# Slot attention of layer 1: conv taps read the projections in PSUM, gates come from Sigmoid, and w is normalised and turned at another place

## The diff under test

ScalarE no longer copies a projection to SBUF: the first tap and VectorE's three other taps read PSUM where the matmuls left it, so the projections sit in other banks and are issued at other places (w first, then k, q and v). The decay gates are a Sigmoid read straight from PSUM, and the output gate is copied from PSUM and then put through Sigmoid. The sum of squares of w comes from a Square on ScalarE and eight matmuls with a column of ones; w is transposed at the end of the mixing. ScalarE copies `pairs`, which VectorE did before, and the order of the front and tail on all three engines is new. The diff, cut to its core:

```diff
-    ORDER = (K, W, Q, V)
-    IN_BANK = (6, 4, 6, 0)
+    ORDER = (W, K, Q, V)
+    IN_BANK = (2, 6, 2, 0)
+    FIRST_IN_BANK = (2, 6, 4, 0)
+    GATE_BANK = 6
+    SUMS_BANK = 2
     EPS = 1e-5
...
-w_tok = q_in[:, :, :].rearrange("p h t -> p (h t)").rearrange("p (u m) -> p u m", u=U)
+w_sq = g_temp[:, :, :].rearrange("p u n -> p (u n)").rearrange("p (h t) -> p h t", h=HG)
...
         def levels(n, ahead):
...
                 pe.wait_ge(pairs_ready, n + 1)
-                project(2, n + 1, 2)
+                project(0, n + 1)
...
+                if ahead and l in (NL - 1, NL - 2):
+                    pe.wait_ge(state_ready, 2 * n + 2)
+                    project(1, n + 1, (NL - 1 - l,))
                 if l >= 2:
...
         def softmax(n, ahead):
-            pe.wait_ge(heads.out_loaded, 32 * (n // B) + 32)
-            pe.wait_ge(state_ready, 2 * n + 2)
-            for h in range(HG):
-                last = nc.tensor.matmul(c.psum[:, 6 + h // 2, (h % 2) * T:(h % 2 + 1) * T],
-                                        w_gate[:, h * P:(h + 1) * P],
-                                        gate_T[:, :], start=True, stop=True)
-            last.then_inc(gate_done, 1)
-            for half in range(2):
+            def turn_scores(half):
                 pe.wait_ge(sT_ready, 2 * n + half + 1)
...
                 last.then_inc(s_turned, 1)
-            for half in range(2):
-                if ahead:
-                    project(3, n + 1, 0, (half,))
-                if half == 0:
-                    pe.wait_ge(gate_exp, n + 1)
+            def turn_weights(half):
                 pe.wait_ge(a_ready, 2 * n + half + 1)
...
+            if ahead:
+                pe.wait_ge(conv_step, convolved(0, n + 1))
+                project(2, n + 1, (0,))
+            turn_scores(0)
+            turn_scores(1)
+            if ahead:
+                project(2, n + 1, (1,))
+                pe.wait_ge(conv_step, convolved(1, n + 1))
+            pe.wait_ge(heads.out_loaded, 32 * (n // B) + 32)
+            pe.wait_ge(state_ready, 2 * n + 2)
+            for h in range(HG):
+                last = nc.tensor.matmul(c.psum[:, GATE_BANK + h // 2, (h % 2) * T:(h % 2 + 1) * T],
+                                        w_gate[:, h * P:(h + 1) * P],
+                                        gate_T[:, :], start=True, stop=True)
+            last.then_inc(gate_done, 1)
+            if ahead:
+                project(3, n + 1, (0,))
+            pe.wait_ge(gate_copied, n + 1)
+            turn_weights(0)
+            if ahead:
+                project(3, n + 1, (1,))
+            turn_weights(1)
...
         def mixing(n, ahead):
-            ahead2 = n + 2 < STEPS
-            if ahead:
-                pe.wait_ge(pre_ready, 4 * n + 8)
...
-                        last = nc.tensor.matmul(bank_of(r, l % 2), lefts[:, l, r, :],
+                        last = nc.tensor.matmul(bank_of(r, 5 - l % 2), lefts[:, l, r, :],
                                                 right_pair(aT[:, half * HG, :], r % 2 * P, BANK_KIND, l),
...
                     last.then_inc(mix_done, 1)
-                if l == 1 and ahead:
-                    pe.wait_ge(pre_ready, 4 * n + 7)
+                if l == 0 and ahead:
                     decay_logits(n + 1)
-                if ahead2 and l in (1, 3):
-                    project(0, n + 2, 6, (l // 2,))
+            if ahead:
+                turn_w(n + 1)
             pe.wait_ge(mix_kept, NL * n + NL)
...
+        def turn_w(m):
+            pe.wait_ge(w_squared, m + 1)
+            pe.wait_ge(conv_step, convolved(2, m))
+            for i in range(U):
+                h = i // HG * 2 + i % 2
+                last = nc.tensor.matmul(c.psum[:, SUMS_BANK, i:i + 1], w_sq[:, h, place_of(h, i // 2 % 2)],
+                                        c.ones[:, 0:1], start=True, stop=True)
+            last.then_inc(w_summed, 1)
+            pe.wait_ge(gates_ready, 4 * m + 4)
+            for i in range(U):
+                last = nc.tensor.transpose(bank_of(i, 6), chunk(W, i), c.ident)
+            last.then_inc(w_turned, 1)
...
                 pe.wait_ge(silu_done, 4 * m + 3)
-                if ahead2:
-                    pe.wait_ge(pre_ready, 4 * (m + 1) + 1)
-                for i in range(U):
-                    last = nc.tensor.transpose(bank_of(i, 6), chunk(W, i), c.ident)
-                last.then_inc(w_turned, 1)
-                pe.wait_ge(g_ready, m + 1)
+                pe.wait_ge(eps_added, m + 1)
                 for i in range(U):
...
                 last.then_inc(pairs_done, 1)
-                if n is None:
-                    pe.wait_ge(w_copied, m + 1)
-                    project(1, m + 1, 6)
-                pe.wait_ge(silu_done, 4 * m + 4)
-                for i in range(U):
-                    last = nc.tensor.transpose(bank_of(i, 0), chunk(V, i), c.ident)
-                last.then_inc(v_turned, 1)
-            if ahead2 and n is not None:
-                pe.wait_ge(w_copied, m + 1)
-                project(1, m + 1, 6)
-            if m is not None and n is not None:
-                turn_k(m)
-            if n is not None:
-                turn_output(0)
-                turn_output(1)
-            if m is not None:
                 pe.wait_ge(bw_ready, m + 1)
-                if ahead2:
-                    pe.wait_ge(pre_ready, 4 * (m + 1) + 2)
                 for i in range(U):
...
                 last.then_inc(bw_turned, 1)
-                if n is None:
-                    turn_k(m)
+                pe.wait_ge(silu_done, 4 * m + 4)
+                for i in range(U):
+                    last = nc.tensor.transpose(bank_of(i, 0), chunk(V, i), c.ident)
+                last.then_inc(v_turned, 1)
+                turn_k(m)
             if n is not None:
+                turn_output(0)
+                turn_output(1)
                 output(0)
...
     def _(act):
...
         def first_tap(p, m):
-            w = ORDER[p]
-            act.wait_ge(pre_ready, 4 * m + p + 1)
+            w, bank = ORDER[p], in_bank(p, m)
+            act.wait_ge(projected, 4 * m + p + 1)
             for h in range(HG):
-                last = nc.scalar.activation(conv_in(w)[:, h, :], pre[:, p % 2, h, PAD:PAD + T], ACT.Copy,
+                last = nc.scalar.activation(act_in[:, w, h, :],
+                                            c.psum[:, bank + h // 2, (h % 2) * T:(h % 2 + 1) * T], ACT.Copy,
                                             scale=conv_all[:, min(w, V), m * HG + h, TAPS - 1:TAPS])
             last.then_inc(first_tap_done, 1)
+        def square_w(m):
+            act.wait_ge(silu_done, 4 * m + 1)
+            nc.scalar.activation(w_sq, act_in[:, W, :, :], ACT.Square).then_inc(w_squared, 1)
+        def w_rnorm_of(m):
+            act.wait_ge(eps_added, m + 1)
+            nc.scalar.activation(sums[:, :], sums[:, :], ACT.Ln).then_inc(log_done, 1)
+            act.wait_ge(log_done, m + 1)
+            nc.scalar.activation(sums[:, :], sums[:, :], ACT.Exp, scale=-0.5).then_inc(w_rnorm, 1)
...
             nc.scalar.activation(state_v[:, :, :], c.banks(6, 1, P), ACT.Copy).then_inc(state_ready, 1)
+            if ahead:
+                first_tap(0, n + 1)
             take_lefts(5)
-            if ahead:
-                act.wait_ge(w_turned, n + 1)
-                first_tap(1, n + 1)
             take_lefts(4)
             if ahead:
-                take(2, n + 1, 2)
+                first_tap(1, n + 1)
             take_lefts(3)
-            if ahead:
-                act.wait_ge(bw_ready, n + 1)
-                first_tap(2, n + 1)
             take_lefts(2)
...
         def softmax(n, ahead):
-            act.wait_ge(gate_done, n + 1)
-            for h in range(HG):
-                last = nc.scalar.activation(gate[:, h, :],
-                                            c.psum[:, 6 + h // 2, (h % 2) * T:(h % 2 + 1) * T],
-                                            ACT.Exp, bias=minus_bias_all[:, n * HG + h:n * HG + h + 1], scale=-1.0)
-            last.then_inc(gate_exp, 1)
+            if ahead:
+                act.wait_ge(s_state_done, n + 1)
+                first_tap(2, n + 1)
             for half in range(2):
...
                 last.then_inc(a_ready, 1)
+                if half == 0:
+                    act.wait_ge(gate_done, n + 1)
+                    nc.scalar.activation(gate[:, :, :], c.banks(GATE_BANK, 2, T), ACT.Copy).then_inc(gate_copied, 1)
             for half in range(2):
...
             if ahead:
-                take(3, n + 1, 0)
                 first_tap(3, n + 1)
...
         def gates(m):
...
-            nc.scalar.activation(firsts[:, 0:2, :, 0], steps[:, 0:2, 1:P + 1], ACT.Exp).then_inc(gates_ready, 1)
...
-            nc.scalar.activation(g_temp[:, :, :], c.banks(2, 2, P), ACT.Abs).then_inc(g_abs, 1)
...
-            nc.scalar.activation(g_temp[:, :, :], g_temp[:, :, :], ACT.Exp, scale=-1.0).then_inc(g_abs, 1)
...
```

(193 more changed lines are left out.)

39 lines of the change are left out of this document (10 added, 29 removed).

## The computation

```python
def short_conv(x, w):                       # 4 taps along time, causal
    xp = jnp.pad(x, ((0, 0), (K - 1, 0), (0, 0)))
    return silu(sum(xp[:, i:i + t] * w[:, i] for i in range(K)))
q = short_conv(h @ Wq, cq); k = short_conv(h @ Wk, ck)
v = short_conv(h @ Wv, cv); w = short_conv(h @ Ww, cv)
g = jax.nn.log_sigmoid(h @ Wf1 @ Wf2)
beta = jax.nn.sigmoid(h @ Wb)
w = w * lax.rsqrt(jnp.sum(w * w, axis=-1, keepdims=True) + 1e-6)      # per head
def step(carry, xs):                        # over the tokens
    Sk, Sv = carry
    gt = jnp.exp(g_t); bw = b_t[:, :, None] * w_t
    Sk = Sk * gt[:, :, None, :] + k_t[..., :, None] * bw[:, :, None, :]
    Sv = Sv * gt[..., None] + bw[..., None] * v_t[:, :, None, :]
    a = softmax(einsum('bhd,bhdm->bhm', q_t, Sk) * SCALE)
    return (Sk, Sv), einsum('bhm,bhmd->bhd', a, Sv)
gate = h @ Wg1 @ Wg2 + bg2
o = o * lax.rsqrt(jnp.mean(o * o, axis=-1, keepdims=True) + 1e-5) * norm_w * jax.nn.sigmoid(gate)
return o.reshape(b, t, -1) @ Wo
```

## The kernel as it stood

| what | before |
|---|---|
| time, median of 3 runs | 781.21 us (777.92 to 782.94) |
| the profiled execution, its own time | 787.17 us |
| its span on the slowest core (6) | 785.1 us |
| spans of the 8 cores | 767.4 to 785.1 us |
| busy over the span: PE, DVE, ACT, POOL | 82%, 58%, 48%, 7% |
| DVE busy from the first levels to the end of the second mixing (430.0 to 568.6 us) | 121.3 of 138.6 us |
| DVE busy, end of mixing to masks (490.3 to 504.8 us) | 11.4 of 14.5 us |
| DVE busy, levels (520.6 to 541.6 us) | 18.5 of 21.0 us |
| DVE busy, mixing (549.6 to 568.7 us) | 17.5 of 19.1 us |
| half a projection on PE (8 matmuls of 256 columns) | 1.89 us |
| `first_tap`, 4 heads on ACT | 1.70 us |
| copy of two PSUM banks on ACT | 1.02 us |
| table load on ACT | 1.28 us |

### Its profile

One profiled execution on the slowest core, in us unless ns is written; L12 is line 12 of the kernel. 1 busy time (PEld: TensorE's weight loads), 2 busy tenths in 40 slices (PEclk: granted clock), 3 DMA queues, 4 the chain that ended last, 5 costly groups with the idle time before them and its releaser, 6 DMA issues. The chain is left out here.

```text
span 785.1 us, 10144 instructions; the slowest of 8 cores (767.4 to 785.1 us)
## 1 busy us (share of the span) xinstructions
PE 643.8 (82%) x3724; PEld 562.4 (72%) x3724; DVE 459.0 (58%) x1014; ACT 378.6 (48%) x922; POOL 56.2 (7%) x42
## 2 busy tenths in 40 slices
PE   3789998998978975977988787967796767775997
PEld 2558987997977974766777676956695656764776
DVE  1574646746745232122097889898989898475231
ACT  1555574574483352031285548554755574343420
POOL 1100010010001002000000300030003000300000
PEclk9979999999999998877587778999999989879899
DMA  7730300300001002400258101030000000000400
GB/s 179 232 95 1 94 1 28 94 1 28 2 2 27 2 1 43 156 1 0 19 134 217 47 3 39 11 111 22 20 13 28 1 1 13 30 0 6 148 0 14
DMA packets 40381, 36.56 MB, mean 47 GB/s; under 512 B 15321, under 2 KB 30508, under 8 KB 40332
## 3 DMA queue, kind: packets, MB, share of 16 engines
q1 hardware_dynamic: 40332, 35.91, 16.6%
HBM read 35.65 MB, written 0.26 MB: 46 GB/s over the span
## 5 line engine op out<-in xcount | busy, mean ns | idle before, releaser
L2482 DVE SCALAR_TENSOR_TENSOR s_act_in<-s_pre,s_conv_all,s_act_in 128x256 f32<-128x256 f32 x144 | 76.8, 593 | 10.1 <-ACT s_act_in L2279 9.8
L1087 DVE SCALAR_TENSOR_TENSOR d_qkv<-d_pre,d_conv_all,d_qkv 128x256 f32<-128x256 f32 x144 | 62.0, 495 | 5.3 <-ACT d_qkv L948 4.9
L2123 PE MATMUL psum<-s_sq,s_lefts 128*128 128x128 f32 x224 | 41.1, 342 | 16.5 <-DVE s_sq L2590 11.5
L2123 PEld LDWEIGHTS psum<-s_sq,s_lefts 128*128 128x128 f32 x224 | 36.0, 236 | 22.2 <-issue 11.2
L2067 PE MATMUL psum<-s_pairs_level,s_uj 128*128 128x128 f32 x224 | 34.2, 296 | 20.3 <-DVE psum L2537 18.8
L780 PE MATMUL psum<-d_X,d_a_all 128*128 128x128 f32 x384 | 48.6, 281 | 2.5 <-ACT d_X L970 2.5
L720 PE MATMUL psum<-hT,h_w_in 128*128 128x256 f32 x192 | 46.1, 391 | 5.0 <-ACT d_v_tok L963 3.3
L780 PEld LDWEIGHTS psum<-d_X,d_a_all 128*128 128x128 f32 x384 | 45.9, 196 | 3.9 <-issue 3.1
L1137 DVE COPY_PREDICATED d_X<-lower_pair_masks,psum 128x256 f32<-128x256 uint32 x40 | 19.9, 497 | 49.1 <-PE psum L810 49.1
L2067 PEld LDWEIGHTS psum<-s_pairs_level,s_uj 128*128 128x128 f32 x224 | 29.6, 204 | 24.3 <-issue 14.1
L720 PEld LDWEIGHTS psum<-hT,h_w_in 128*128 128x128 f32 x192 | 36.3, 196 | 10.7 <-ACT d_v_tok L963 4.1
(11 more groups left out here) (370 smaller groups left out, 1470.7 us busy)
## 6 DMA issues: line engine op xcount, KB each, us to landing
ahead<-L_ffn_routed_w SPq DMA_DIRECT2D x2, 1408.0 KB, 15.0
h_w_in<-L_attn_wq SPq DMA_DIRECT2D x4, 512.0 KB, 4.3
h_w_in<-L_attn_wk SPq DMA_DIRECT2D x4, 512.0 KB, 6.4
h_w_in<-L_attn_wv SPq DMA_DIRECT2D x4, 512.0 KB, 7.7
h_w_o<-L_attn_wo SPq DMA_DIRECT2D x4, 512.0 KB, 4.5
h_w_in<-L_attn_Wk SPq DMA_DIRECT2D x4, 512.0 KB, 5.0
h_w_in<-L_attn_Ww SPq DMA_DIRECT2D x4, 512.0 KB, 6.5
h_w_in<-L_attn_Wq SPq DMA_DIRECT2D x4, 512.0 KB, 6.5
```

Of the source, the lines that this page charges most:

```text
L1087: nc.vector.scalar_tensor_tensor(to, pre[:, w, h, tap:tap + T], conv_all[:, w, tap, m * HG + h:m * HG + h + 1], to, ALU.mult, ALU.add).the ...
L2123: last = nc.tensor.matmul(bank_of(r, l % 2), lefts[:, l, r, :], right_pair(aT[:, half * HG, :], r % 2 * P, BANK_KIND, l), start=True, stop ...
L2482: nc.vector.scalar_tensor_tensor(to, pre[:, p % 2, h, at:at + T], conv_all[:, min(w, V), m * HG + h, tap:tap + 1], to, ALU.mult, ALU.add). ...
```

## A guess before measuring

VectorE was taken to bound the kernel (busy 121.3 of 138.6 us where the change acts). Terms -7 - 6 + 11 - 1 = -3 us from 781, one more taken for shorter waits: 777 us, 80% between 763 and 790.

## Timing with the edit

The edit cost 2.4% of the run time.

The changed kernel takes 799.85 us (median of 4 runs, 798.46 to 808.22) against 781.65 us before (777.92 to 782.94): the ratio is 1.0235, with a 95% interval of 1.0187 to 1.0283. It is slower by 18 us, and the forecast was 777 us. The profiled execution took 798.9 us with a span of 797.1 us on its slowest core (1).

A forecast was written before the change was run, and what follows sets the result against it.

The forecast's parts named there:

- Softmax and mixing: Later steps: q's projection and first tap before the exponentials, two more convolves, mixing 1.7 us shorter: +3.7 us, three times.
- Levels: Levels: delays of +2.3 and +1.7 us come out even if taps reading PSUM escape GpSimd's slowing.
- the later first scaling: Levels: the scaling at 520.6 waits for w's first tap, behind the state copies, and one convolve: +2.3 us.
- Tail: Tail and front: VectorE loses 4.9 us, but outputs wait for ScalarE's copy of v: -2 us, three times.
- First step: First step: 48 taps take 20.4 us, begin 1 us earlier; first lefts near 421 instead of 428.4: about -7 us.
- Last step: The last step of the attention gains 1 us.
- The rival that I had named: Levels: taps reading PSUM slowed by GpSimd or TensorE, +4 us in each of three: 790 us; slower by over 1%: 0.24.

The follow-up runs named there:

- each half of the tail: Changed kernel with only ScalarE's order of the reordered tail: tail 16.4 to 17.4 us; with only TensorE's order: 17.3 to 18.4 us.

## Afterwards

### Why the prediction was wrong

The forecast was 777 us, no real change; measured were 799.85 us against 781.65. Below, "three steps" is the time from the first product of `lefts` in step 1 to that of step 4, in the median of the 8 cores: 234.8 us before, 249.4 in the changed kernel. The main cause of the slowdown is the new order of work, at two places, and not any operation that the change brought in. At the first, in the softmax, q's second half projection and its first tap stand before the exponentials, and eight taps before the mixing: 7.8 us between the first maximum and the first product of the mixing, where 3.9 had been. With q's projection and taps put back into the levels alone, three steps took 239.2 instead of 249.4 us. At the second, in the tail, the turning (transposing) of the outputs stands behind the turning of k and so behind ScalarE's late copy of v, and the squares of the outputs' second half behind ScalarE's copy of bwT: the tail takes 19.3 us, 18.2 before, though VectorE is busy 4.5 us less in it (10.4 instead of 14.9). With the outputs turned ahead of k, and squared ahead of ScalarE's copies, it took 14.4 us, three steps 234.9 us and the kernel 773.6 us. With both repaired three steps took 220.9 us and the kernel 764.5, where the kernel before took 777.2 on the same chip.

Step by step:

- Softmax and mixing, forecast +3.7 us a step from projection, first tap and two more convolves on the path, less a shorter mixing: right. From the first maximum to the last mixing scaling it took 28.7 us instead of 25.2, +3.5 (the mixing began 4.7 us later, forecast 5.4, and was 1.1 shorter, forecast 1.7). This was foreseen, so it is no part of the error, but it is the larger part of the slowdown against the kernel before, 10.5 of 18.2 us.
- Levels, forecast even, if taps that read PSUM escape GpSimd's disturbance: right in the median, 22.2 us against 22.6, and the escape is real. Of the terms set against it, the later first scaling (+2.3 us) was too large on five cores, where it came 0.3 us later; on the other three it was 1.9. Four taps beside GpSimd take 1.64 us, where they had taken up to 3.48 (first GpSimd in the kernel before, then both in the changed kernel):

```profile
521.85 2.71 POOL L2717 TENSOR_TENSOR s_pairs_level<-s_pairs,square_mats 128x512 f32<-128x512 f32 x2 [5.71 <-PE psum L2067]
...
519.57 1.30 POOL L2666 TENSOR_TENSOR s_pairs_level<-s_pairs,square_mats 128x512 f32<-128x512 f32 x1 [7.54 <-PE psum L2065]
519.87 1.64 DVE L2451 SCALAR_TENSOR_TENSOR s_act_in<-psum,s_conv_all,s_act_in 128x254 f32<-128x254 f32 x4
```

  The Trainium skill, "SBUF — State Buffer", section "Who interferes with whom", says that a VectorE instruction with two SBUF inputs contends with a GpSimd instruction that reads SBUF, and one with at most one SBUF input does not. The trace agrees: 3.48 us with the projection in SBUF, 1.64 with it in PSUM, both with GpSimd at work.
- Tail, forecast -2 us a step: this step failed. It took 1.1 us more, and 3.1 us in each of three steps is 9.3 us of the error. The forecast took 4.9 us of VectorE's work off (4.5 by the trace) and saw that the outputs' turning now waits for v's copy, but priced that wait at under 3 us, without walking ScalarE's queue. That queue holds bwT (1.02 us), the squares of the second half (from 492.9 to 494.4), pairs (1.04) and v (1.00) one after the other, and the first of them waits for bw's turning. All of VectorE's saved time came back as idle time, and a microsecond more: it idles 3.3 us in the tail before and 8.7 to 9.0 after. Some of that is TensorE's clock, which the forecast left out: behind 3.79 us of idling it was granted 0.56 for the late transposes (17 matmuls busy for 3.28 us), and 1.00 where they no longer waited (17 in 2.40 us).
- First step, forecast -7 us: from its first tap to its first `lefts` 32.3 us instead of 34.8, -2.5, so 4.5 us of the error. The 48 taps take 20 us as forecast, but on core 1 2.0 us pass before the second projection's first tap is ready, the norm of w comes 1.0 + 1.7 us behind the last tap, and VectorE's masks wait 2.3 us for pairs, which ScalarE copies behind bwT. The taps were also to begin 1 us earlier; in the median they began 1.4 us later, after 7.85 us of VectorE idling instead of 6.42.
- Last step, forecast -1 us: from its first `lefts` to the last output it took 60.1 instead of 58.1. The saving is there: on three cores (3, 6 and 7) it took 56.9 us, on the other five 60.1 to 60.3. Most of the difference lies between the end of the mixing and the last output, where TensorE's granted clock differs and the work does not. Cores 0 and 7 of the changed kernel, then core 0 of the kernel before; the columns are the window, its length, busy time of PE, PEld, DVE, ACT and POOL with their instructions, granted clock, DMA share and rate:

```profile
713.13:729.26 16.13, 11.94 (x60) 9.86 (x58) 5.24 (x12) 4.06 (x21) 0.00 (x0) 0.79 0.00 1
...
701.87:715.10 13.23, 8.93 (x59) 7.60 (x57) 5.24 (x12) 4.07 (x21) 0.00 (x0) 1.00 0.00 1
...
694.08:706.98 12.90, 8.96 (x59) 7.62 (x57) 5.24 (x11) 4.09 (x21) 0.00 (x0) 1.00 0.01 1
```

  So this step missed by the clock, which the forecast left out, and not by its order.
- Left out altogether: the clock, and with it the spread of the cores. The misses above sum to 9.3 + 4.5 + 3 = 17 us on the median core, from -4 to +13. The later begin of the taps and the slower cores are the rest, some 5 us. Levels of the second step on two cores of the changed kernel, 0 and then 2, columns as above:

```profile
505.36:529.99 24.63, 20.00 (x122) 17.67 (x122) 14.58 (x39) 9.10 (x19) 7.64 (x5) 0.86 0.11 37
...
508.46:529.88 21.42, 16.79 (x122) 14.95 (x122) 14.58 (x38) 9.00 (x19) 7.64 (x5) 1.00 0.22 55
```

  The same 122 matmuls take 20.0 us at a granted clock of 0.86 and 16.8 at 1.00, and VectorE waits for them: 3.2 us a step, in two steps on three of the eight cores. Part of TensorE's time there ran at the lower of its two levels (1.2 instead of 2.4 GHz). What makes some cores fall and others not was not settled.
- Not in the forecast, and without effect: Sigmoid needs a table of its own, and there are 14 loads where there were 8. With Copy and Identity in Sigmoid's place, and 5 loads less, the attention gained nothing. The Trainium skill, "ScalarE: Activation LUTs", section "Table sets: the hidden batching unit", lists Sigmoid in a set apart from exp and ln, and gives about 2.7 us for a change of set. The trace agrees on the first; on the second it shows less, a load of 1.28 us and the next instruction 1.30 us after the load began (402.81 and 404.11 in the first step of the changed kernel).

The rival that I had named, taps slowed in PSUM (790 us), is ruled out: 12 of them take 5.03 us against 5.09 in the first step, and four beside GpSimd 1.64. The time went the way of that rival for another reason.

### What to carry to other kernels

When a change takes work off the busiest engine and reorders its helpers too, walk each helper's queue up to the instruction that the busy engine waits for next. A copy moved to ScalarE is free only if nothing on the path stands behind it in ScalarE's program. Put work for the next step where the busy engine already idles: q's projection and taps cost 2.7 us in and behind the levels, and 5.4 us between the first maximum and the mixing. And where two chains meet in one wait, repair both before judging either: about 2 us for each half of the tail, 4.9 for both.

### What the runs showed of the hardware

A sum over partitions by matmul with a column of ones was no cheaper than a transpose. Eight such sums, which the trace shows as 16 matmuls of one column, took 1.84 us, and eight transposes of 128x128 blocks, shown as eight, 1.07:

```profile
483.84 1.84 PE L2160 MATMUL psum<-square_mats,s_g_temp 128*128 128x1 f32 x16
...
485.55 1.07 PE L2165 MATMUL psum<-square_mats,s_act_in 128*128 128x128 f32 x8
```

Each of them has its own 128x128 weights. The weight loads of the sums kept TensorE busy for 9.1 us in all for 64 of them, those of the transposes for 4.6 us for 32, about 0.14 us each: the single column saves nothing there, and the sums need twice as many. That the weight loads set the pace is my reading; no run varied the number of columns.
